# Alignment and quantised feed-forward on one core: weight rounding and context split taken off GpSimd, the left flag made in the walk

## Chip, cores and metric

One core of one Trainium2 chip runs the whole program. The metric is device microseconds of one execution, the median of several runs.

## What is computed

For each of 8 sequences, `x` (512 tokens of 512) is normalised; the 77 context rows are aligned to the 512 tokens by dynamic time warping over their Euclidean distances, and each context row is added to the tokens that it is aligned with. A quantised feed-forward layer follows: weights rounded to int8 per row, activations to uint8 with one step size for the whole tensor.

```python
D = sqrt(max(aa + bb - 2 * context @ tokens.T, 0))      # 77 x 512 for each sequence
R[i, j] = D[i, j] + min(R[i-1, j], R[i, j-1], R[i-1, j-1])
# walk back from (76, 511): diagonal if it is smallest, else up, else left
x = x + scatter_add(context[i_idx] at j_idx)
q(w) = clip(round(w / s), -128, 127) * s,  s = max(|w| of a row) / 127
x = x + q(relu(q(layernorm(x)) @ q(w1).T + q(b1))) @ q(w2).T + q(b2)
```

## The kernel before

The program is written by hand for each engine, with semaphores. Its stages follow each other.

*Distances* (to about 87 us): tokens are normalised on VectorE, transposed on PE in fp32 and multiplied with the context; ACT takes roots, GpSimd applies a correction (lines 410 to 419). The distances go to DRAM and come back skewed, so that 128 partitions hold 8 sequences times 16 blocks of 33 columns, each block one step behind its left neighbour.

*Fill*: 92 steps (`SK`) on VectorE, lines 776 to 790. A step is a scan along a block's 33 columns (L779), a flag for the diagonal (L782), the minimum that the next step needs (L785), a shuffle that hands the last column to the block on the right (L787), and a flag for the left move (L789). The next scan waits for the shuffle and the minimum.

*Walk*: 92 steps back. In each, one look-up on VectorE (L853) picks, per partition, the table entry at the code where the path stands, and one PE multiply (L1076) hands it to the neighbour block; its result in PSUM is the next look-up's code. Behind each look-up stands one filler instruction: for each chunk of 8 rows (`WB`) three of `way_on` (L804, L809, L813), which turn flags into the look-up table by a scan, and in the other five steps a piece of `w2_max` (L827 to L838), the maxima of W2's rows and their scales.

*Weights*: ACT scales a tile and adds a large constant (L539), which rounds it; GpSimd takes the constant off and writes bf16 (L424, into `wqb`, which lies in `ybuf`); PE transposes it in four pieces (L1064); ACT copies it out of PSUM (L551). W1's 16 tiles go through this at the start of the fill, W2's during the walk: PE has one piece behind each walk multiply from step 31 on.

*Context split*: to gather exactly with bf16 matmuls, the context is split in three bf16 parts HI, MID and LO. ACT rounds (L566, L574), GpSimd subtracts (L430, L437). All of it lies in the walk.

*Path and gather*: codes are cut into pieces (L863 to L868), transposed on PE (L1088), compared with the columns (L878), and each sequence's 0/1 path matrix is made on VectorE for the first (L883) and on GpSimd for the others (L449 to L453). PE multiplies it with the three parts (L1102), VectorE adds the result to x (L896) and takes its statistics.

*Layers*: two matmul stages (L1143, L1180) with the quantisation between them.

The order of the work around the change on PE is: W1 transposes, walk multiplies with W2 pieces between them, code matmuls, gather. On ACT: W1 scaling and copying out, W2 scaling in groups of four tiles as their scales come, with HI and MID between, then the normalised tokens (L589, into `ybuf`). On GpSimd: corrections, roundings and subtractions in turn, paths. The sync queue loads W2 over W1's raw tiles when W1's roundings are done (L339).

## Time and profile before

| | |
|---|---|
| median of 3 runs | 554.92 us (553.67 to 554.93) |
| span of the profiled execution | 546.1 us; no other time of it is on record |
| busy: VectorE | 431.4 us (79%) |
| busy: PE, ACT, GpSimd | 384.2, 301.3, 204.0 us |
| mean granted clock of PE | 0.803; 0.9 to 1.0 to about 75 us, 0.5 in fill and walk |

The span runs from the first to the last instruction. Engines work beside each other, so busy times don't add up to it; a stage costs what its longest chain of dependent instructions costs. PE is TensorE's matmul, PEld its weight load, DVE VectorE, ACT ScalarE, POOL GpSimd. In a timeline a row's second number is its duration, and the bracket says how long the engine had been idle and what ended it. A VectorE instruction may start before the one ahead has ended.

### The profile page before, as it was taken

How to read it: one execution, taken by the hardware profiler on the slowest of the kernel's cores; microseconds unless marked ns; L12 is line 12 of the kernel's file. 1: busy time of each engine (PE TensorE's matmuls, PEld its weight loads, DVE VectorE, ACT ScalarE, POOL GpSimd, SP SyncE). 2: the span in 40 equal slices, each digit the busy share in tenths (PEclk: the TensorE clock that was granted, in tenths of full speed). 3: DMA queues.
4: the chain of work that ended last, by engine and by line, in shares of the span. 5: the costliest groups of instructions: out<-in, count | busy, mean ns of one | idle time of the engine just before them, and what ended most of it. 6: DMA issues, size and time to landing. Idle time of an engine off the chain costs nothing.

```text
span 546.1 us, 6384 instructions
## 1 busy us (share of the span) xinstructions
PE 384.2 (70%) x1807; PEld 191.4 (35%) x1807; DVE 431.4 (79%) x1382; ACT 301.3 (55%) x408; POOL 204.0 (37%) x180
## 2 busy tenths in 40 slices
PE   2988844300022333598965999999998999999875
PEld 2654522100011111335544444444443444444322
DVE  5999985999999998699997359966677777777052
ACT  2655647600005363107778899999997994415050
POOL 2053454300005555044405400000000099999937
PEclk9989985555555555557786899999999999999968
DMA  8988842340000000023342368730002379898924
GB/s 284 359 278 155 168 70 44 134 176 1 1 0 1 0 1 0 2 117 134 134 184 67 145 278 346 307 154 0 0 0 78 95 314 379 310 384 307 365 95 154
DMA packets 33681, 82.19 MB, mean 151 GB/s; under 512 B 15366, under 2 KB 15622, under 8 KB 26742
## 3 DMA queue, kind: packets, MB, share of 16 engines
q1 hardware_dynamic: 33126, 81.90, 42.7%
q14 instruction: 18, 0.15, 0.1%
q8 instruction: 9, 0.15, 0.1%
q10 hardware_dynamic: 528, 0.00, 0.0%
HBM read 45.46 MB, written 36.43 MB: 150 GB/s over the span
## 4 chain that ended last, share of the span: by engine, by line
DVE 38%; PE 24%; DMA 13%; issue 10%; POOL 8%; SPq 4%; ACT 2%; ACTq 0%; POOLq 0%; DVEq 0%
PE bank L1143 21%; DVE big L853 6%; POOL w1q_store L472 5%; DMA cost_dram<-big 4%; DVE big L779 4%; DVE big L896 3%; DVE stats L905 3%; DMA big<-in_x 3%; DVE big L787 2%; DVE part L827 2%; POOL w1q_store L467 2%; DVE big L789 2%; SPq L296 2%; DVE big L813 2%; DVE big L782 2%
## 5 line engine op out<-in xcount | busy, mean ns | idle before, releaser
L1143 PE MATMUL bank<-xq_store,w1q_store 128*128 (+1 forms) x512 | 111.9, 382 | 3.7 <-DVE xq_store L953 3.7
L1180 PE MATMUL bank<-w2q_store,xq_store 128*128 128x512 bf16 x448 | 100.2, 386 | 6.4 <-DVE xq_store L981 6.1
L611 ACT ACTIVATE big<-bank,aff 128x512 f32<-128x512 f32 x128 | 96.8, 797 | 10.3 <-PE bank L1143 2.2
L467 POOL TENSOR_TENSOR w1q_store<-w1q_store,ctx_rows 128x512 f32<-128x512 f32 x32 | 51.4, 1636 | 129.6 <-DMA ctx_rows<-b_dram 128.5
L622 ACT ACTIVATE big<-big,magic,qsc 128x2048 f32<-128x2048 f32 (+1 forms) x35 | 64.8, 1936 | 48.7 <-DMA big<-h_dram 46.0
L1076 PE MATMUL bank<-walked,walk 128*128 128x1 bf16 x91 | 16.9, 186 | 95.8 <-DVE big L853 95.8
L966 DVE TENSOR_REDUCE hmax<-big x30 | 67.3, 2284 | 17.5 <-ACT big L611 17.5
L981 DVE TENSOR_SCALAR xq_store<-big 128x2048 bf16<-128x2048 f32 (+1 forms) x35 | 57.0, 1662 | 25.8 <-ACT big L622 25.8
L1143 PEld LDWEIGHTS bank<-xq_store,w1q_store 128*128 128x128 bf16 x512 | 50.4, 99 | 65.0 <-issue 5.6
L539 ACT ACTIVATE xq_store<-xq_store,magic,wsc 128x512 f32<-128x512 f32 x32 | 24.7, 814 | 78.2 <-DVE wsc L838 71.5
L1180 PEld LDWEIGHTS bank<-w2q_store,xq_store 128*128 128x128 bf16 x448 | 43.9, 99 | 62.5 <-DVE xq_store L981 9.6
L424 POOL TENSOR_SCALAR ybuf<-xq_store 128x512 bf16<-128x512 f32 x32 | 20.8, 654 | 97.1 <-ACT xq_store L539 96.3
L472 POOL TENSOR_TENSOR w1q_store<-w1q_store,ybuf 128x512 f32<-128x512 f32 x31 | 46.7, 1534 | 8.6 <-DVE ybuf L999 8.6
L1076 PEld LDWEIGHTS bank<-walked,walk 128*128 128x128 bf16 x91 | 9.5, 104 | 109.5 <-DVE big L853 109.5
L853 DVE SCALAR_TENSOR_TENSOR big<-codes,bank,big 128x68 f32<-128x68 f32 x91 | 38.2, 420 | 6.6 <-PE bank L1076 6.5
L1064 PE MATMUL bank<-identb,ybuf 128*128 128x128 bf16 x128 | 26.2, 288 | 18.3 <-POOL ybuf L424 18.1
L999 DVE TENSOR_TENSOR ybuf<-bank,ctx_rows 128x512 f32<-128x512 f32 x32 | 21.2, 686 | 18.6 <-POOL w1q_store L472 11.4
L1102 PE MATMUL bank<-xq_store,big 77*128 77x512 bf16 x96 | 32.3, 509 | 2.6 <-DVE big L883 2.3
L1045 PE MATMUL bank<-w2q_store,big 128*77 128x512 f32 x64 | 31.0, 607 | 0.1
L1114 PE MATMUL bank<-ident,ybuf 128*128 128x128 f32 x128 | 25.3, 358 | 7.8 <-ACT ybuf L589 7.5
L779 DVE TENSOR_TENSOR_SCAN big<-big 128x33 f32<-128x33 f32 x92 | 27.3, 296 | 2.5 <-DMA big<-cost_dram 2.5
L589 ACT ACTIVATE ybuf<-big,small 128x512 f32<-128x512 f32 x32 | 24.1, 808 | 7.9 <-DVE small L912 7.9
(135 smaller groups left out, 625.1 us busy)
## 6 DMA issues: line engine op xcount, KB each, us to landing
h_dram<-big SPq DMA_DIRECT2D x16, 1024.0 KB, 3.9
big<-h_dram SPq DMA_DIRECT2D x16, 1024.0 KB, 8.2
x_dram<-big SPq DMA_DIRECT2D x8, 1024.0 KB, 3.9
w1q_store<-x_dram SPq DMA_DIRECT2D x8, 1024.0 KB, 5.3
big<-in_x SPq DMA_DIRECT2D x7, 1024.0 KB, 15.5
out<-w1q_store SPq DMA_DIRECT2D x7, 1024.0 KB, 5.0
xq_store<-in_L_ffn_w SPq DMA_DIRECT2D x2, 2048.0 KB, 15.9
xq_store<-in_L_ffn_w SPq DMA_DIRECT2D x1, 4096.0 KB, 12.7
```

What stands on the lines that cost most here:

```text
L467: g.tensor_tensor(XB[:, odd, q, :], XB[:, odd, q, :], b2row, ALU.add).then_inc(x2_biased, 1)
L472: g.tensor_tensor(XB[:, odd, q, :], XB[:, odd, q, :], ybuf[:, q, :], ALU.add).then_inc(sum_ready, 1)
L611: a.activation(H[:, n % 4, f, :], bank[(f + 4) % 8][:, :], ACT.Relu, bias=aff[:, 1, f:f + 1], scale=aff[:, 0, f:f + 1]).then_inc(hidden_re ...
L622: a.activation(H[:, i % 4, f:f + m, :], H[:, i % 4, f:f + m, :], ID, bias=magic[:, :], scale=qsc[:, 1, 1:2]).then_inc(hidden_scaled, 1)
L779: v.tensor_tensor_scan(row(t + 1, 1, CW), M[:, t * CW:t * CW + CW], COST[:, t * CW:t * CW + CW], row(t + 1, 0, 1), ALU.min, ALU.add).then_ ...
L853: v.scalar_tensor_tensor(out=junk, in0=both, scalar=at, in1=N3[:, t, :].unsqueeze(1).broadcast_to([P, 2, RW]), op0=ALU.is_equal, op1=ALU.m ...
L966: v.tensor_reduce(hmax[:, bass.ds(n + start, 1)], big[:, bass.ds(n * (4 * S), 4 * S)], AX, ALU.max).then_inc(hidden_max, 1)
L981: v.tensor_scalar(HQ[:, i % 2, f:f + m, :], H[:, i % 4, f:f + m, :], MAGIC, 255.0, ALU.subtract, ALU.min).then_inc(hidden_rounded, 1)
L1045: last = t.matmul(d, ctxT[:, k, b * T:b * T + T], YT[:, b % 2, k, :], start=(k == 0), stop=(k == K - 1))
L1102: last = t.matmul(bank[4 + n % 4][:, :], path[b % 2][:, q * P:q * P + P], part_[:, b, :], start=first, stop=(part_ is LO))
L1143: last = t.matmul(bank[(f + 4) % 8][:, :], W1[:, k, f * P:f * P + P], tokens(k), start=(k == 0), stop=(k == K - 1))
L1180: last = t.matmul(bank[4 * odd + q][:, :], HQ[:, odd, f, q * P:q * P + P], W2[:, f, :], start=(f == 0), stop=(f == NF - 1))
```

## The change

GpSimd no longer rounds weights: PE transposes the scaled fp32 tile with the large constant in it, and ACT takes the constant off in its copy out of PSUM. The context split goes to PE: the context times an identity minus the parts so far (a negative identity, `minusb`), summed in PSUM, two sequences at a time; ACT rounds the rests. It stands ahead of W2's weights on ACT and ahead of the walk on PE. The parts lie in `ybuf` (HI), over the context's own rows (LO, MID) and in a spare stretch; the normalised tokens go to `staged` instead of `ybuf`. The left flag is no longer made in each fill step but for a chunk of 8 rows in the walk, as one more filler; the table's second column of codes is the code less a half in place of the code plus 40, so that a maximum in the scan does what a multiply and a sum did, and the scan of a chunk is cut in two. A chunk has four fillers; `w2_max` has four steps of eight, and the three last instructions of a scale share one. The pieces come from three unchained instructions, and the ends are no longer corrected.

```diff
-DIAG = 40.0
+HALF = 0.5
...
-        "codes": np.broadcast_to(np.concatenate([c, c + DIAG]), (P, 2 * RW)).astype(np.float32).copy(),
+        "codes": np.broadcast_to(np.concatenate([c, c - HALF]), (P, 2 * RW)).astype(np.float32).copy(),
...
-            sp.wait_ge(weights_rounded, NF)
+            sp.wait_ge(weights_turned, NF)
...
-            sp.wait_ge(third_part, B)
...
+            g.memset(unmagic[:, :], -MAGIC).then_inc(setup_done, 1)
...
-            g.tensor_copy(codesb[:, :], codes[:, 0:RW]).then_inc(setup_done, 1)
-            pool.wait_ge(setup_done, 8)
+            g.tensor_scalar(codesb[:, :], codes[:, 0:RW], 2.0, 1.0, ALU.mult, ALU.add).then_inc(setup_done, 1)
+            g.tensor_scalar(minusb[:, :], ident[:, :], -1.0, None, ALU.mult).then_inc(setup_done, 1)
+            pool.wait_ge(setup_done, 10)
...
-            for n in range(2 * NF):
-                pool.wait_ge(weights_scaled, n + 1)
-                if n >= 8:
-                    pool.wait_ge(weights_turned, n - 7)
-                g.tensor_scalar(wqb[:, n % 8, :], RAW[:, n % NF, :], -MAGIC, 1.0, ALU.add,
-                                ALU.mult).then_inc(weights_rounded, 1)
-                if n in (NF + 3, NF + 7):
-                    for b in range(n - NF - 3, n - NF + 1):
...
-                        pool.wait_ge(first_part, b + 1)
-                        g.tensor_tensor(ctx_rows[0:T, b, :], ctx_rows[0:T, b, :], HI[:, b, :],
-                                        ALU.subtract).then_inc(first_rest, 1)
-                if n in (NF + 11, NF + 15):
-                    pool.wait_ge(weights_rounded, NF + 12)
-                    for b in range(n - NF - 11, n - NF - 7):
...
-                        pool.wait_ge(second_part, b + 1)
-                        g.tensor_tensor(LO[:, b, :], ctx_rows[0:T, b, :], MID[:, b, :],
-                                        ALU.subtract).then_inc(third_part, 1)
...
-                    if b == 2:
-                        pool.wait_ge(ends_moved, 1)
...
-                src = bank[m % 4][:, 0:256].bitcast(BF16).rearrange("p (k f) -> p k f", k=4)
+                src = bank[m % 4][:, :].rearrange("p (k f) -> p k f", k=4)
...
-                a.activation(dst, src, ID).then_inc(weights_copied, 1)
+                a.activation(dst, src, ID, bias=unmagic[:, :]).then_inc(weights_copied, 1)
...
                     turned(n - 2)
+            for b in range(B):
+                a.activation(HI[:, b, :], ctx_rows[0:T, b, :], ID).then_inc(first_part, 1)
+            for b in range(0, B, 2):
+                for n in range(2):
+                    act.wait_ge(first_rest, b + n + 1)
+                    a.activation(MID[b + n], bank[4 + n][0:T, :], ID).then_inc(second_part, 1)
+                for n in range(2):
+                    act.wait_ge(second_rest, b + n + 1)
+                    a.activation(LO[b + n], bank[4 + n][0:T, :], ID).then_inc(third_part, 1)
...
                         weights(n)
-                if t == 0:
-                    act.wait_ge(weights_rounded, NF + 4)
-                    for b in range(B):
-                        a.activation(HI[:, b, :], ctx_rows[0:T, b, :], ID).then_inc(first_part, 1)
-                else:
+                if t > 0:
                     for n in range(NF + 4 * t - 4, NF + 4 * t):
                         turned(n)
-                if t == 1:
-                    act.wait_ge(weights_rounded, NF + 8)
-                    for b in range(B):
-                        act.wait_ge(first_rest, b + 1)
-                        a.activation(MID[:, b, :], ctx_rows[0:T, b, :], ID).then_inc(second_part, 1)
...
-                    a.activation(ybuf[:, q, :], X[:, b, q, :], ID, bias=small[:, b % 2, 6, q:q + 1],
+                    a.activation(staged[:, q, :], X[:, b, q, :], ID, bias=small[:, b % 2, 6, q:q + 1],
...
-                v.tensor_tensor(L3[:, t, 1:RW], row(t + 1, 0, CW), M[:, t * CW:t * CW + CW],
-                                ALU.is_lt).then_inc(vector_step, 1)
-            chain[0] += 2 * SK
+            chain[0] += SK
             dve.wait_ge(vector_step, chain[0])
...
+            dve.wait_ge(dtw_step, 3 * SK - 1)
             N3 = M.rearrange("p (t j) -> p t j", j=RW)
+            R3 = R.rearrange("p (t j) -> p t j", j=RW)
+            M3 = M[:, 0:SK * CW].rearrange("p (t j) -> p t j", j=CW)
...
                     return
+                h = (a + e) // 2
                 if n == 0:
-                    v.scalar_tensor_tensor(out=F3[:, a:e, 1:RW], in0=F3[:, a:e, 1:RW], scalar=DIAG + 1,
+                    v.tensor_tensor(L3[:, a:e, 1:RW], R3[:, a + 1:e + 1, 0:CW], M3[:, a:e, :],
+                                    ALU.is_lt).then_inc(ways_on, 1)
+                elif n == 1:
+                    v.scalar_tensor_tensor(out=F3[:, a:e, 1:RW], in0=F3[:, a:e, 1:RW], scalar=HALF,
                                            in1=codes[:, 1:RW].unsqueeze(1).broadcast_to([P, e - a, CW]),
                                            op0=ALU.mult, op1=ALU.add).then_inc(ways_on, 1)
-                elif n == 1:
-                    dve.wait_ge(ways_on, 3 * k + 1)
-                    v.scalar_tensor_tensor(out=F3[:, a:e, 1:RW], in0=L3[:, a:e, 1:RW], scalar=0.0,
-                                           in1=F3[:, a:e, 1:RW], op0=ALU.is_equal, op1=ALU.mult).then_inc(ways_on, 1)
                 else:
-                    dve.wait_ge(ways_on, 3 * k + 2)
-                    v.tensor_tensor_scan(M[:, a * RW:e * RW], L[:, a * RW:e * RW], F[:, a * RW:e * RW], OUT,
-                                         ALU.mult, ALU.add).then_inc(ways_on, 1)
+                    lo, hi = (h, e) if n == 2 else (a, h)
+                    dve.wait_ge(ways_on, 4 * k + 2)
+                    v.tensor_tensor_scan(M[:, lo * RW:hi * RW], L[:, lo * RW:hi * RW], F[:, lo * RW:hi * RW], OUT,
+                                         ALU.mult, ALU.max).then_inc(ways_on, 1)
...
-                n, i = j // 11, j % 11
+                n, i = j // 9, j % 9
                 if n >= K:
...
-                elif i == 8:
+                else:
...
-                elif i == 9:
...
-                else:
...
-            for n in range(3):
+            for n in range(4):
...
                 if n % WB == 0:
-                    dve.wait_ge(ways_on, 3 * (n // WB) + 3)
+                    dve.wait_ge(ways_on, 4 * (n // WB) + 4)
                 at = ends[:, 1:2] if n == 0 else bank[6][:, t:t + 1]
...
-                if n % WB < 3:
+                if n % WB < 4:
                     way_on(n // WB + 1, n % WB)
                 else:
-                    w2_max((WB - 3) * (n // WB) + n % WB - 3)
+                    w2_max((WB - 4) * (n // WB) + n % WB - 4)
             dve.wait_ge(looked_up, SK)
-            link(v.tensor_copy(wcodes[:, 0, SK - 1:SK], ends[:, 1:2]))
-            link(v.tensor_copy(wcodes[:, 0, 0:SK - 1], bank[6][:, 0:SK - 1]))
-            link(v.tensor_scalar(wcodes[:, 1, :], wcodes[:, 0, :], DIAG + 0.5, -DIAG, ALU.is_ge, ALU.mult))
-            link(v.tensor_tensor(wcodes[:, 2, :], wcodes[:, 0, :], wcodes[:, 1, :], ALU.add))
-            link(v.tensor_scalar(wcodes[:, 1, :], walked[:, :], DIAG + 0.5, -DIAG - 1, ALU.is_ge, ALU.mult))
-            v.tensor_tensor(wcodes[:, 3, :], walked[:, :], wcodes[:, 1, :], ALU.add).then_inc(pieces_ready, 1)
+            v.tensor_scalar(wcodes[:, 0, SK - 1:SK], ends[:, 1:2], 2.0, None, ALU.mult).then_inc(pieces_ready, 1)
+            v.tensor_scalar(wcodes[:, 0, 0:SK - 1], bank[6][:, 0:SK - 1], 2.0, None, ALU.mult).then_inc(pieces_ready, 1)
+            v.tensor_scalar(wcodes[:, 1, :], walked[:, :], 2.0, 2.0, ALU.mult, ALU.add).then_inc(pieces_ready, 1)
             dve.wait_ge(pieces_turned, 1)
...
-            dve.wait_ge(compared, 2)
-            link(v.tensor_scalar(span[0:T, 0, :], span[0:T, 0, :], -1.0, None, ALU.add))
-            v.tensor_scalar(span[0:T, 1, :], span[0:T, 1, :], 1.0, None, ALU.add).then_inc(ends_moved, 1)
...
                 if k == 0:
-                    pe.wait_ge(weights_rounded, n + 1)
+                    pe.wait_ge(weights_scaled, n + 1)
                     if n == 0:
...
                         pe.wait_ge(weights_copied, n - 3)
-                ins = t.transpose(bank[n % 4][:, 64 * k:64 * k + 64].bitcast(BF16), wqb[:, n % 8, k * P:k * P + P],
-                                  identb[:, :])
+                ins = t.transpose(bank[n % 4][:, k * P:k * P + P], RAW[:, n % NF, k * P:k * P + P], ident[:, :])
                 if k == 3:
...
+            def split_context(b):
...
+                pe.wait_ge(squares_ready, B)
+                for n in range(2):
+                    if b >= 2:
+                        pe.wait_ge(third_part, b + n - 1)
+                    pe.wait_ge(first_part, b + n + 1)
+                    t.matmul(bank[4 + n][0:T, :], ident[0:T, 0:T], ctx_rows[0:T, b + n, :], start=True, stop=False)
+                    t.matmul(bank[4 + n][0:T, :], minusb[0:T, 0:T], HI[:, b + n, :], start=False,
+                             stop=True).then_inc(first_rest, 1)
+                for n in range(2):
+                    pe.wait_ge(second_part, b + n + 1)
+                    t.matmul(bank[4 + n][0:T, :], ident[0:T, 0:T], ctx_rows[0:T, b + n, :], start=True, stop=False)
+                    t.matmul(bank[4 + n][0:T, :], minusb[0:T, 0:T], HI[:, b + n, :], start=False, stop=False)
+                    t.matmul(bank[4 + n][0:T, :], minusb[0:T, 0:T], MID[b + n], start=False,
+                             stop=True).then_inc(second_rest, 1)
...
+            for b in range(0, B, 2):
+                split_context(b)
```

## Rows read from the trace of the kernel before

**Rows 1.** The page: the span, and the chain that ended last, by line.
```profile
span 546.1 us, 6384 instructions
...
PE bank L1143 21%; DVE big L853 6%; POOL w1q_store L472 5%; DMA cost_dram<-big 4%; DVE big L779 4%; DVE big L896 3%; DVE stats L905 3%; DMA big<-in_x 3%; DVE big L787 2%; DVE part L827 2%; POOL w1q_store L467 2%; DVE big L789 2%; SPq L296 2%; DVE big L813 2%; DVE big L782 2%
```
**Rows 2.** Stretches of the span: length, PE, PEld, DVE, ACT, POOL busy, granted clock, DMA.
```profile
122.00:152.00 30.00, 0.00 (x0) 0.00 (x0) 30.00 (x289) 0.00 (x0) 0.00 (x0) 0.50 0.00 1
...
190.00:215.00 25.00, 9.85 (x60) 4.30 (x60) 23.16 (x89) 13.98 (x24) 12.69 (x14) 0.50 0.00 0
```
**Rows 3.** Timeline of VectorE in the fill, undisturbed: start us, us, engine, line, operation.
```profile
130.22 0.28 DVE L779 TENSOR_TENSOR_SCAN big<-big 128x33 f32<-128x33 f32 x1
...
130.66 0.15 DVE L787 STREAM_SHUFFLE big<-big 128x1 f32<-128x1 f32 x1
130.72 0.18 DVE L789 TENSOR_TENSOR big<-big 128x33 f32<-128x33 f32 x1
130.84 0.29 DVE L779 TENSOR_TENSOR_SCAN big<-big 128x33 f32<-128x33 f32 x1
...
135.23 0.28 DVE L779 TENSOR_TENSOR_SCAN big<-big 128x33 f32<-128x33 f32 x1
```
**Rows 4.** Timeline: the fill's first scan, GpSimd beside the fill, the last scan.
```profile
90.88 0.47 DVE L779 TENSOR_TENSOR_SCAN big<-big 128x33 f32<-128x33 f32 x1 [2.52 <-DMA big<-cost_dram]
...
94.22 0.62 POOL L424 TENSOR_SCALAR ybuf<-xq_store 128x512 bf16<-128x512 f32 x1 [0.57 <-ACT xq_store L539]
...
94.30 0.57 DVE L789 TENSOR_TENSOR big<-big 128x33 f32<-128x33 f32 x1
...
152.13 0.29 DVE L779 TENSOR_TENSOR_SCAN big<-big 128x33 f32<-128x33 f32 x1
```
**Rows 5.** Timeline of VectorE at the start of the walk, no weight transposes yet.
```profile
154.37 0.29 DVE L853 SCALAR_TENSOR_TENSOR big<-codes,ends,big 128x68 f32<-128x68 f32 x1
...
154.59 0.43 DVE L804 SCALAR_TENSOR_TENSOR big<-big,codes 128x264 f32<-128x264 f32 x1
...
154.95 0.29 DVE L853 SCALAR_TENSOR_TENSOR big<-codes,bank,big 128x68 f32<-128x68 f32 x1
...
155.76 0.72 DVE L813 TENSOR_TENSOR_SCAN big<-big 128x272 f32<-128x272 f32 x1
...
156.40 0.27 DVE L853 SCALAR_TENSOR_TENSOR big<-codes,bank,big 128x68 f32<-128x68 f32 x1
```
**Rows 6.** Timeline of VectorE at the end of the walk, with weight transposes on PE.
```profile
219.85 0.43 DVE L813 TENSOR_TENSOR_SCAN big<-big 128x136 f32<-128x136 f32 x1
...
220.22 0.29 DVE L853 SCALAR_TENSOR_TENSOR big<-codes,bank,big 128x68 f32<-128x68 f32 x1
...
224.91 0.29 DVE L853 SCALAR_TENSOR_TENSOR big<-codes,bank,big 128x68 f32<-128x68 f32 x1 [0.28 <-PE bank L1076]
```
**Rows 7.** Timeline of the walk while GpSimd subtracts the context.
```profile
212.62 4.88 POOL L437 TENSOR_TENSOR xq_store<-ctx_rows,xq_store 77x512 bf16<-77x512 f32 x4
213.14 1.11 DVE L853 SCALAR_TENSOR_TENSOR big<-codes,bank,big 128x68 f32<-128x68 f32 x1
```
**Rows 8.** Groups by line: count, busy us and mean ns of one, idle before.
```profile
L838 DVE RECIPROCAL wsc<-wsc 128x1 f32<-128x1 f32 x4 | 0.6, 158 | 0.0
```
**Rows 9.** Timeline behind the last look-up.
```profile
225.25 0.16 DVE L863 CAST wcodes<-ends 128x1 bf16<-128x1 f32 x1
...
226.68 2.30 PE L1088 MATMUL bank<-identb,wcodes 128*77 128x8 bf16 x32 [1.25 <-DVE wcodes L868]
```
**Rows 10.** Timeline of PE: six fp32 products of the distances, back to back.
```profile
71.30 2.74 PE L1045 MATMUL bank<-w2q_store,big 128*77 128x512 f32 x6
```
**Rows 11.** Groups by line: fp32 transposes of the normalised tokens, matmul and weight load.
```profile
L1114 PE MATMUL bank<-ident,ybuf 128*128 128x128 f32 x128 | 25.3, 358 | 7.8 <-ACT ybuf L589 7.5
...
L1114 PEld LDWEIGHTS bank<-ident,ybuf 128*128 128x128 f32 x128 | 20.7, 188 | 13.4 <-ACT ybuf L589 12.4 <-issue 0.7
```
**Rows 12.** Timeline of PE: the first 24 products of the gather.
```profile
231.31 10.42 PE L1102 MATMUL bank<-xq_store,big 77*128 77x512 bf16 x24 [2.33 <-DVE big L883]
```

More of the change, by code:

```diff
@@ L149, in build @@
         path = [tail[0:T, 528 + 264 * n:792 + 264 * n].bitcast(BF16) for n in range(2)]
-        HI, MID, LO = [xq_store[0:T, 2048 * n:2048 * n + 2048].bitcast(BF16).rearrange("p (b d) -> p b d", b=B)
-                       for n in range(3)]
+        HI = ybuf[0:T, :, :].rearrange("p n s -> p (n s)").bitcast(BF16).rearrange("p (b d) -> p b d", b=B)
+        first_mid = big[:, 2 * half - 768:2 * half - 256].bitcast(BF16).rearrange("p (b d) -> p b d", b=2)
+        halves = ctx_rows[0:T, :, :].rearrange("p b d -> p (b d)").bitcast(BF16).rearrange("p (b n d) -> p b n d",
+                                                                                           b=B, n=2)
+        LO = [halves[:, b, 0, :] for b in range(B)]
+        MID = [first_mid[0:T, b, :] if b < 2 else halves[:, b - 2, 1, :] for b in range(B)]
+        staged = xq_store[:, 6144:8192].rearrange("p (q d) -> p q d", q=Q)
         RAW = xq_store[:, :].rearrange("p (n s) -> p n s", n=NF)
@@ L232, in build @@
         second_part = sem("second_part")
+        second_rest = sem("second_rest")
         third_part = sem("third_part")
@@ L876, in on_path @@
                     dve.wait_ge(path_ready, b)
-                for n, op in ((0, ALU.is_ge), (1, ALU.is_le)):
+                for n, op in ((0, ALU.is_gt), (1, ALU.is_lt)):
                     ins = v.tensor_tensor(spans[n].rearrange("p (c j) -> p c j", c=C), c3, sp3[n], op)
@@ L1082, in _ @@
                 turn_weights(NF + j // 4, j % 4)
-            pe.wait_ge(pieces_ready, 1)
+            pe.wait_ge(pieces_ready, 3)
             for n in range(2):
                 for c in range(C):
-                    last = t.matmul(bank[7][0:T, n * P + c * B:n * P + c * B + B], wcodes[:, 2 + n, c:c + T],
+                    last = t.matmul(bank[7][0:T, n * P + c * B:n * P + c * B + B], wcodes[:, n, c:c + T],
                                     identb[:, c:c + C * (B - 1) + 1:C], start=True, stop=True)
@@ L1097, in gather @@
                     if n == 0:
-                        pe.wait_ge(squares_ready, B)
+                        pe.wait_ge(third_part, B)
                     if n >= 4:
                         pe.wait_ge(x2_ready, n - 3)
-                    for part_, first in ((HI, True), (MID, False), (LO, False)):
-                        last = t.matmul(bank[4 + n % 4][:, :], path[b % 2][:, q * P:q * P + P], part_[:, b, :],
-                                        start=first, stop=(part_ is LO))
+                    for part_, first in ((HI[:, b, :], True), (MID[b], False), (LO[b], False)):
+                        last = t.matmul(bank[4 + n % 4][:, :], path[b % 2][:, q * P:q * P + P], part_,
+                                        start=first, stop=(part_ is LO[b]))
                     last.then_inc(gathered, 1)
```

12 lines of the change are left out of this document (5 added, 7 removed).

## Prediction

> **What bounds it now.** I read four views in this order. The page first: one core, span 546.1 us, and a chain of waits that, apart from the two matmul layers, goes over VectorE lines of the alignment (the look-up of the walk, L853, alone 6%) [rows 1]. The table of stretches next: in 122 to 152 us only VectorE works (30.00 of 30.00 us; PE, ACT and POOL zero), and in 190 to 215 us, inside the walk, GpSimd works 12.69 of 25 us beside a VectorE that is 93% busy [rows 2]. Then the timeline of the fill of the cost table and of the walk, undisturbed [rows 3, 5, 6] and with GpSimd at work [rows 4, 7]. What to see: the same instruction takes 0.18 us alone and 0.57 us while GpSimd rounds a weight tile (0.62 us), and a look-up of 0.29 us takes 1.11 us while GpSimd subtracts. Both stages are a single chain of dependent VectorE steps, so each such stretch goes straight into the end.
>
> **The fill.** 92 steps, the first scan at 90.88, the last at 152.13: 61.25 us for 91 intervals [rows 4]. Undisturbed, eight steps take 135.23 - 130.22 = 5.01 us, 0.626 each [rows 3], so 91 would take 57.0. The change takes GpSimd's 16 roundings of W1 out of the fill's start and nothing else works there on VectorE's operands: **4.3 us** gained.
>
> The change also takes the left compare (L789) out of each step. I give that **nothing**. The next scan needs the shuffle's result. The shuffle starts at 130.66 and lasts 0.15, ending at 130.81; the scan starts at 130.84 [rows 3]. L789 starts in that gap (130.72) and the scan starts 0.12 behind it, so both explanations fit to 0.01 us: the scan follows L789's slot, or it follows the shuffle's end by 0.03 us. The shuffle stays, so its end stays. Bounds: 0 to 0.12 us a step, 91 x 0.12 = 10.9 us; I take 0 because the 0.03 us from end to start cannot go below zero and is all that would be left to gain.
>
> **Between fill and walk.** Last scan to first look-up is 154.37 - 152.13 = 2.24 us now [rows 4, 5]. After: the scan's 0.28 and 0.04 of wait, the compare of 264 elements (0.36 to the next start, as L804 at 154.59 to the look-up at 154.95), the flag product 0.43 and 0.03 of wait, a half scan at 0.37 to the next start and one at 0.43 + 0.03 (the 136-element scan of rows 6): 1.97 us. **0.3 us** gained.
>
> **The walk.** Look-ups start at 154.37 first and 224.91 last: 70.54 us for 91 intervals [rows 5, 6]. Undisturbed, eight steps take 224.91 - 220.22 = 4.69, 0.586 each [rows 6]; one without a weight transpose beside it takes 0.58 [rows 5]. 91 x 0.586 = 53.3 us. The 17.2 us above this are two things. Eleven of the chunks' scans have 272 elements: the look-up's own 0.22 and then 0.64 from scan to next look-up make 0.86 instead of 0.586 [rows 5], 0.27 x 11 = 3.0 us. The other 14.2 us I put to GpSimd: 16 roundings of W2 and 16 subtractions of the context lie in the walk.
>
> The change takes both away. Half scans have 136 elements; such a one is in the trace (the last chunk): 0.37 to the next look-up, a step of 0.59 [rows 6]. The compare, now a fourth filler of a chunk, has 264 elements like L804 and fits the same slot (0.22 + 0.36 = 0.58). The multiply by the inverted flag (L809) goes in exchange. So no filler of a chunk lengthens a step. What does is the merged end of each W2 scale: three dependent tiny instructions of 0.158 us [rows 8] with two waits of 0.03, behind 0.22 us of look-up, make 0.67 to 0.75 instead of 0.586. Four of these: 0.3 to 0.7, I take 0.5. The walk becomes 53.8 us: **16.7 us** gained. The scale of the last tile group comes one step later in the walk than before (step 71 for 70), and GpSimd's hop between ACT and PE is gone, so the supply of W2 tiles is no tighter.
>
> What this puts elsewhere: the context split becomes 16 fp32 and 24 bf16 matmuls of 512 columns on PE and 24 ACT copies, all ahead of the walk's multiplies in PE's order. An fp32 one took about 0.43 us (six in 2.74) at the full clock [rows 10], an estimate of 0.86 at the half clock that rows 2 show; a bf16 one takes 0.43 there (24 in 10.42) [rows 12]. Sum 13.8 + 10.4 = 24 us, in a stretch where PE and ACT have over 30 us idle [rows 2]: cost zero. Were ACT's copies not overlapped at all, up to ten more microseconds would still fit. W1's fp32 transposes lie beside ACT, which is the bound there; nobody in the fill waits for them. The sync queue's W2 load now waits for PE's 16th transpose instead of GpSimd's 16th rounding, under 1 us later, and its data is first read in the walk, some 50 us on.
>
> **After the walk.** Last look-up to first code matmul is 226.68 - 224.91 = 1.77 us [rows 6, 9]. Six chained instructions become three without links: the first starts 0.34 behind the look-up (225.25) and the third ends at about 0.8. But PE has five transposes left behind its last multiply (four of the last tile and one more), now in fp32: between 0.19 (weight load) and 0.36 us (matmul) each [rows 11], I take 0.27, starting 0.2 before the look-up, so PE is free at about 1.15. **0.6 us** gained (bounds 0.2 and 1.0). The two corrections of the ends (L887, L888) go too, but the fourth gather product of the first batch is paced by PE at 0.43 us a matmul [rows 12], so their end is covered by PE: zero.
>
> **Sum.** 4.3 + 0.3 + 16.7 + 0.6 = 21.9 us. Span 546.1 - 21.9 = 524.2. The profiled execution has only its span on record; the median of the runs, 554.92, stands 8.8 above it. I leave that as it is: 554.92 - 21.9 = **533.0 us**. A measurement of this kernel can tell about 0.3% (1.7 us) from no change.
>
> **Rivals.**
> *A, the forecast:* 531 to 536, chance 0.72.
> *B, the fill's step shrinks by the slot of the compare:* 0.12 x 91 = 10.9 us more, 522.1; half of it 527.5. For it: the scan does start one slot behind L789. Against: it also starts 0.03 behind the shuffle's end [rows 3]. Chance 0.10. The Trainium skill's page "VectorE: DVE Perf Modes", section "Rules for kernel authors", holds that in chained VectorE work the number of instructions counts and not the semaphores; by that the time would be B's. Here L789 is still running (to 130.90) when the scan starts, which that rule does not expect.
> *C, slower: PE becomes the bound of the walk.* Each of 60 walk steps has a transpose between two multiplies in PE's order, now in fp32. Fully exposed, weight load and matmul cost 0.188 + 0.358 = 0.546 us [rows 11], 60 x 0.546 = 32.8: 565.8. It decides from 21.9 / 60 = 0.365 us a step. Against: with bf16 transposes the step is 0.586 as against 0.58 without, so they lie wholly inside VectorE's part [rows 5, 6]. Chance 0.03; a tenth of a microsecond exposed (539) 0.06.
> *D, PE's clock is up when the gather starts,* since fp32 keeps PE busier: of the first 12 gather matmuls' 5.2 us half goes, 530.4. The granted clock was 0.50 throughout the walk [rows 2]. Chance 0.07.
> *E, GpSimd is not what stretches VectorE:* then 4.3 and 14.2 us fall away and 3.4 stay, 551.5. Against it is that every stretched instruction in rows 4 and 7 overlaps a GpSimd one. Chance 0.02.
>
> **Numbers.** The time is A's. The range 527 to 538 takes in A, D, the smaller half of B and most of the partly exposed C, and leaves out about 0.18. Faster by over 0.3%: A, B, D, E and nearly all of partial C, 0.95; within 0.3%: 0.02; slower: 0.03.
>
> **What will show it.** Right: no GpSimd instruction between the last cost correction and the first path product; fill scans 0.626 apart from first to last; look-ups 0.586 apart, no step over 0.75; first look-up to last 54 us; code matmuls about 1.2 us behind the last look-up, held by PE. B would show as scans 0.51 apart, C as look-ups waiting for PE with steps over 0.65 from step 31 on, D as clock 1.0 in the first gather, E as look-ups of 0.8 us with GpSimd idle. The prediction is wrong if a new wait of over 5 us stands anywhere between 85 and 215 us.

## Result, and the profile after

The changed kernel takes 531.99 us (median of 4 runs, 530.05 to 535.58), the kernel before 554.29 in the same comparison: ratio 0.9594, 95% interval 0.955 to 0.9638, 22.3 us faster. 533.0 was forecast. The profiled execution after took 530.72 us with a span of 528.9, so some 1.8 us lie outside a span.

The page after, its span and the chain that ended last, by line (to compare with [rows 1]):
```profile
span 528.9 us, 6331 instructions
...
PE bank L1138 18%; POOL w1q_store L457 5%; DMA cost_dram<-big 5%; DVE big L765 5%; DVE big L836 4%; DVE big L873 3%; DVE stats L882 3%; DMA big<-in_x 3%; DVE big L773 3%; ACT big L597 2%; DVE part L813 2%; POOL w1q_store L452 2%; SPq L301 2%; DMA big<-h_dram 2%; ACT big L608 2%
```
The look-up (L853 before, L836 after) fell from 6 to 4% of the chain; the left compare (L789, 2%) and the chunk scans (before's L813, 2%) are no longer among these rows. The two stretches after, the fill and the walk (columns as in [rows 2]):
```profile
93.00:152.00 59.00, 49.59 (x100) 19.78 (x100) 54.95 (x460) 28.24 (x48) 0.00 (x0) 0.51 0.18 72
152.00:207.00 55.00, 36.80 (x154) 17.08 (x155) 51.26 (x276) 20.44 (x31) 0.00 (x0) 0.50 0.00 1
```
GpSimd has no instruction in either. PE, idle before in 122 to 152 us, now works through most of the fill. The two chains, as instructions of one line (count, shortest/median/longest in ns, first and last start), first those of before, then those of after:
```profile
L779 DVE TENSOR_TENSOR_SCAN big<-big x92: 272/286/685, 90.9 to 152.1; 128x33 f32<-128x33 f32 x92
L853 DVE SCALAR_TENSOR_TENSOR big<-codes,bank,big x91: 268/295/1174, 155.0 to 224.9; 128x68 f32<-128x68 f32 x91
```
```profile
L765 DVE TENSOR_TENSOR_SCAN big<-big x92: 284/286/289, 93.7 to 150.7; 128x33 f32<-128x33 f32 x92
L836 DVE SCALAR_TENSOR_TENSOR big<-codes,bank,big x91: 274/295/296, 153.3 to 206.4; 128x68 f32<-128x68 f32 x91
```
The medians did not move. The longest did: 685 to 289 ns, 1174 to 296. The change made no instruction shorter; it took the stretched ones away. The timeline of VectorE and PE after, at the corners of the stages:
```profile
93.69 0.29 DVE L765 TENSOR_TENSOR_SCAN big<-big 128x33 f32<-128x33 f32 x1 [2.52 <-DMA big<-cost_dram]
...
94.14 0.15 DVE L773 STREAM_SHUFFLE big<-big 128x1 f32<-128x1 f32 x1
94.32 0.28 DVE L765 TENSOR_TENSOR_SCAN big<-big 128x33 f32<-128x33 f32 x1
...
150.67 0.29 DVE L765 TENSOR_TENSOR_SCAN big<-big 128x33 f32<-128x33 f32 x1
...
152.75 0.29 DVE L836 SCALAR_TENSOR_TENSOR big<-codes,ends,big 128x68 f32<-128x68 f32 x1
...
206.26 1.31 PE L1041 MATMUL bank<-ident,xq_store 128*128 128x128 f32 x5
206.44 0.29 DVE L836 SCALAR_TENSOR_TENSOR big<-codes,bank,big 128x68 f32<-128x68 f32 x1 [0.28 <-PE bank L1072]
...
207.01 0.18 DVE L848 TENSOR_SCALAR wcodes<-walked 128x92 bf16<-128x92 bf16 x1
207.37 0.82 PE L1084 MATMUL bank<-identb,wcodes 128*77 128x8 bf16 x10
```
From these and [rows 4, 5, 6, 9], in us:

| stage | before | after | forecast |
|---|---|---|---|
| first to last fill scan | 61.25 | 56.98 | 57.0 |
| last scan to first look-up | 2.24 | 2.08 | 1.97 |
| first to last look-up | 70.54 | 53.69 | 53.8 |
| last look-up to first code matmul | 1.77 | 0.93 | 1.15 |
| sum | 135.80 | 113.68 | 113.9 |

The sum fell by 22.1 us, the two spans only by 17.2. The rest lies outside of these stages. The first fill scan waits for a DMA, and in the fourteen profiled executions of this study it starts anywhere from 90.88 (the one before, the earliest of all) to 98.14 us. From the first code matmul to the end they take 319.2 to 322.0 us; before stands near the short end (319.4), after near the long one (321.5). So the stages are compared below by their own lengths.

### The profile page after: what moved, and what is told of

Same layout as the page of the kernel before. It is cut to its first block, busy times and chain, and to the rows that moved or that the text cites. A ratio compares the mean times of both kernels' runs of the same rounds, so it can differ in the third digit from the quotient of the medians.

```text
span 528.9 us, 6331 instructions
## 1 busy us (share of the span) xinstructions
PE 436.4 (83%) x1842; PEld 210.8 (40%) x1863; DVE 405.5 (77%) x1297; ACT 309.7 (59%) x416; POOL 163.3 (31%) x134
## 4 chain that ended last, share of the span: by engine, by line
DVE 35%; PE 21%; DMA 14%; issue 11%; POOL 8%; ACT 5%; SPq 5%; ACTq 0%; POOLq 0%; DVEq 0%
PE bank L1138 18%; POOL w1q_store L457 5%; DMA cost_dram<-big 5%; DVE big L765 5%; DVE big L836 4%; DVE big L873 3%; DVE stats L882 3%; DMA big<-in_x 3%; DVE big L773 3%; ACT big L597 2%; DVE part L813 2%; POOL w1q_store L452 2%; SPq L301 2%; DMA big<-h_dram 2%; ACT big L608 2%
## 5 line engine op out<-in xcount | busy, mean ns | idle before, releaser
L452 POOL TENSOR_TENSOR w1q_store<-w1q_store,ctx_rows 128x512 f32<-128x512 f32 x32 | 53.0, 1688 | 132.5 <-DMA ctx_rows<-b_dram 130.9
L958 DVE TENSOR_SCALAR xq_store<-big 128x2048 bf16<-128x2048 f32 (+1 forms) x35 | 54.7, 1591 | 27.6 <-ACT big L608 27.5
L438 POOL TENSOR_TENSOR big<-big 77x528 bf16<-77x528 bf16 x7 | 8.3, 1186 | 156.1 <-DVE big L858 132.9
L1041 PE MATMUL bank<-ident,xq_store 128*128 128x128 f32 x128 | 44.0, 429 | 14.1 <-ACT xq_store L524 14.1
L457 POOL TENSOR_TENSOR w1q_store<-w1q_store,ybuf 128x512 f32<-128x512 f32 x31 | 44.7, 1474 | 8.6 <-DVE ybuf L976 8.6
L1109 PE MATMUL bank<-ident,xq_store 128*128 128x128 f32 x128 | 23.7, 325 | 11.9 <-ACT xq_store L575 11.3
L1041 PEld LDWEIGHTS bank<-ident,xq_store 128*128 128x128 f32 x128 | 23.2, 200 | 19.5 <-ACT xq_store L524 19.5
L575 ACT ACTIVATE xq_store<-big,small 128x512 f32<-128x512 f32 x32 | 24.1, 806 | 9.0 <-DVE small L889 9.0
L836 DVE SCALAR_TENSOR_TENSOR big<-codes,bank,big 128x68 f32<-128x68 f32 x91 | 26.7, 294 | 3.4 <-PE bank L1072 3.1
L1007 PE MATMUL bank<-ident,w1q_store 128*128 128x128 f32 x128 | 22.2, 321 | 6.1 <-DVE w1q_store L673 4.8
```

Source lines behind the costliest of these rows:

```text
L452: g.tensor_tensor(XB[:, odd, q, :], XB[:, odd, q, :], b2row, ALU.add).then_inc(x2_biased, 1)
L457: g.tensor_tensor(XB[:, odd, q, :], XB[:, odd, q, :], ybuf[:, q, :], ALU.add).then_inc(sum_ready, 1)
L836: v.scalar_tensor_tensor(out=junk, in0=both, scalar=at, in1=N3[:, t, :].unsqueeze(1).broadcast_to([P, 2, RW]), op0=ALU.is_equal, op1=ALU.m ...
L958: v.tensor_scalar(HQ[:, i % 2, f:f + m, :], H[:, i % 4, f:f + m, :], MAGIC, 255.0, ALU.subtract, ALU.min).then_inc(hidden_rounded, 1)
L1041: ins = t.transpose(bank[n % 4][:, k * P:k * P + P], RAW[:, n % NF, k * P:k * P + P], ident[:, :])
```

## Experiments

The theory: GpSimd's instructions hold up VectorE's, 4.3 us of it in the fill and 14.2 in the walk, and the compare cost nothing in the fill step. First to last fill scan, first to last look-up, and the whole from first scan to first code matmul, in us, for both kernels and the twelve experiments (diffs are against the changed kernel where nothing else is said, with cuts marked by dots):

| kernel | fill | walk | whole |
|---|---|---|---|
| before | 61.25 | 70.54 | 135.80 |
| after | 56.98 | 53.69 | 113.68 |
| e8_gpsimd_part | 56.97 | 55.82 | 116.81 |
| e9_flag_part | 60.38 | 69.99 | 133.24 |
| e1_gpsimd_fill | 60.32 | 53.74 | 117.06 |
| e2_gpsimd_walk | 56.96 | 70.89 | 130.85 |
| e12_short_pool | 56.97 | 59.30 | 119.28 |
| e3_one_slot | 56.97 | 53.69 | 113.62 |
| e4_two_slots | 63.81 | 53.69 | 120.56 |
| e5_whole_scan | 56.98 | 56.14 | 116.08 |
| e11_flag_whole | 60.06 | 70.44 | 133.34 |
| e6_split_longer | 56.96 | 67.83 | 127.80 |
| e7_warm_gather | 56.96 | 53.69 | 113.67 |
| e10_shuffle_first | 55.82 | 53.70 | 112.52 |

**The two parts of the change, each alone.** e8 keeps the flags, scans and codes of before:
```diff
+                v.tensor_tensor(L3[:, t, 1:RW], row(t + 1, 0, CW), M[:, t * CW:t * CW + CW],
+                                ALU.is_lt).then_inc(vector_step, 1)
...
-                    lo, hi = (h, e) if n == 2 else (a, h)
+                    v.tensor_tensor_scan(M[:, a * RW:e * RW], L[:, a * RW:e * RW], F[:, a * RW:e * RW], OUT,
+                                         ALU.mult, ALU.add).then_inc(ways_on, 1)
```


> The GpSimd part of the change alone: weights rounded at their copy-out and the context split on TensorE, with the left flags, the scans and the codes of the kernel before (the compare stands in each fill step again, chunk scans of 272 elements, six dependent code instructions). My theory (GpSimd beside VectorE costs 4.3 us in the fill and 14.2 us in the walk): first to last fill scan 57.0 us, first to last look-up 53.7 + 3.0 = 56.7 us, and the codes as before, so about 532.0 + 3.9 = 536 us. Rival (the compare in the fill step, shorter scans and codes made the gain, not GpSimd): fill near 61.2 us, walk near 70 us, about 552 us.

Measured: 534.67 us, ratio 0.9666 (0.9591 to 0.974); fill 56.97, walk 55.82. The fill's whole gain comes with GpSimd's part, the compare standing in the step as ever. The walk came out 0.9 us under the 56.7 expected: whole scans cost 2.45 us (e5 below) and not 3.0, and e8 lacks the 0.4 us of the merged scale ends.

e9 keeps GpSimd's work of before and takes the rest of the change:
```diff
-                a.activation(dst, src, ID, bias=unmagic[:, :]).then_inc(weights_copied, 1)
+                a.activation(dst, src, ID).then_inc(weights_copied, 1)
...
+                g.tensor_scalar(wqb[:, n % 8, :], RAW[:, n % NF, :], -MAGIC, 1.0, ALU.add,
+                                ALU.mult).then_inc(weights_rounded, 1)
```


> The other part alone: left flag made in the walk, halved scans, the half in the code column and the three short code instructions, with GpSimd working in the alignment as in the kernel before. My theory: fill 61.2 us as before (the compare stood in a free slot of the step), walk 70.5 - 3.0 = 67.5 us, 0.9 us less in the codes, about 554.3 - 3.9 = 550 us. Rival (this part made the gain): fill near 57 us, walk near 54 us, about 533 us.

Measured: 551.59 us, ratio 0.9967 (0.9927 to 1.0006). The trace gives 2.6 us of the 3.9: the codes and the gap at the fill's end as expected, but the walk fell by 0.55 us where 3.0 were expected, and the fill by 0.87 where none was. Both are taken up below.

**GpSimd's work put back without its effect.** To the changed kernel, 16 roundings beside the fill (e1), or 16 roundings and 16 subtractions in the walk (e2), written to a spare region that nobody reads; e2's lines:
```diff
+            for n in range(NF, 2 * NF):
+                pool.wait_ge(weights_scaled, n + 1)
...
+                g.tensor_scalar(spare.bitcast(BF16), X[:, 1, 0, :], -MAGIC, 1.0, ALU.add, ALU.mult).then_inc(dummy_done, 1)
...
+                if n % 4 == 3:
+                    for b in range(4):
...
+                        g.tensor_tensor(spare[0:T].bitcast(BF16), X[0:T, 1, 0, :], X[0:T, 1, 1, :], ALU.subtract).then_inc(dummy_done, 1)
```


> The changed kernel with 16 GpSimd operations added beside the fill: after each W1 tile is scaled, GpSimd rounds 128x512 elements of X into a spare region that nobody reads. No other engine waits for them. My theory: these 16 give the fill its 4.3 us back, 57.0 to 61.3 us from first to last scan (0.27 us each), walk unchanged at 53.7 us, about 536 us. Rival (the gain in the fill came from the compare that left the step): fill stays at 57.0 us, 532 us.

Measured: 535.85 us, ratio 0.9711 (0.9628 to 0.9793); fill 60.32, so 3.3 us where 4.3 were expected. Not all 16 roundings lie in the fill, because the first ones end ahead of its first scan. GpSimd's roundings between the first and the last scan, in the kernel before and in e9 (count, shortest/median/longest in ns, first and last start):
```profile
L424 POOL TENSOR_SCALAR ybuf<-xq_store x11: 619/620/620, 90.7 to 102.5; 128x512 bf16<-128x512 f32 x11
L424 POOL TENSOR_SCALAR ybuf<-xq_store x10: 617/618/689, 98.1 to 108.8; 128x512 bf16<-128x512 f32 x10
```
e1 has ten there, like e9. So e1 pays 0.33 us for each of ten, and the kernel before 0.39 for each of eleven.

> The changed kernel with 32 GpSimd operations added beside the walk: after each W2 tile is scaled, a rounding of 128x512 elements of X into a spare region, and after every fourth of them four subtractions of 77x512 elements into it. Nobody waits for them or reads them. My theory: the walk gets most of its 14.2 us back, 53.7 to about 68 us, the fill stays at 57.0 us, about 546 us. Rival (PE, ACT or the scans made the walk slow before): walk stays within 1 us of 53.7, 532 us.

Measured: 548.63 us, ratio 0.9908 (0.9869 to 0.9948); walk 70.89, 17.2 us back. Timeline of e2's walk, GpSimd's row and VectorE's:
```profile
170.91 5.59 POOL L439 TENSOR_TENSOR big<-big 77x512 bf16<-77x512 f32 x4
...
171.19 1.21 DVE L851 SCALAR_TENSOR_TENSOR big<-codes,bank,big 128x68 f32<-128x68 f32 x1
...
173.84 0.41 DVE L828 TENSOR_REDUCE part<-xq_store 128x1 f32<-128x256 f32 x1
174.20 1.05 DVE L851 SCALAR_TENSOR_TENSOR big<-codes,bank,big 128x68 f32<-128x68 f32 x1
```
PE, ACT and VectorE do there what they do in the changed kernel; only GpSimd is new, and the look-up goes from 0.29 to 1.05 and 1.21 us. That these instructions cost the time is shown, whatever they compute. The reduction between two look-ups keeps its 0.41 us.

**How the price grows.** The same 32 with half the columns (e12, against e2):
```diff
-                g.tensor_scalar(spare.bitcast(BF16), X[:, 1, 0, :], -MAGIC, 1.0, ALU.add, ALU.mult).then_inc(dummy_done, 1)
+                g.tensor_scalar(spare[:, 0:128].bitcast(BF16), X[:, 1, 0, 0:256], -MAGIC, 1.0, ALU.add, ALU.mult).then_inc(dummy_done, 1)
...
-                        g.tensor_tensor(spare[0:T].bitcast(BF16), X[0:T, 1, 0, :], X[0:T, 1, 1, :], ALU.subtract).then_inc(dummy_done, 1)
+                        g.tensor_tensor(spare[0:T, 0:128].bitcast(BF16), X[0:T, 1, 0, 0:256], X[0:T, 1, 1, 0:256], ALU.subtract).then_inc(dummy_done, 1)
```


> The changed kernel with the same 32 added GpSimd operations in the walk, each half as long (256 columns instead of 512; results not used). With 512 columns they cost the walk 17.2 us. If a VectorE instruction is held for as long as the GpSimd operation runs, half the columns cost half or less: walk 53.7 + 3 to 9 = 57 to 63 us. If each operation costs a fixed price, whatever its length: walk near 71 us.

Measured: 532.29 us with only two runs (ratio 0.965, 0.9564 to 0.9737), walk 59.30: 5.6 us instead of 17.2. GpSimd's own instructions, by line, in e12 and then in e2:
```profile
L439 POOL TENSOR_TENSOR big<-big 77x256 bf16<-77x256 f32 x16 | 12.1, 756 | 1.3
L434 POOL TENSOR_SCALAR big<-big 128x256 bf16<-128x256 f32 x16 | 6.7, 416 | 104.4 <-ACT xq_store L539 104.4
```
```profile
L439 POOL TENSOR_TENSOR big<-big 77x512 bf16<-77x512 f32 x16 | 20.7, 1296 | 1.3
L434 POOL TENSOR_SCALAR big<-big 128x512 bf16<-128x512 f32 x16 | 11.1, 692 | 103.7 <-ACT xq_store L539 101.8 <-POOL big L434 1.9
```
31.8 us of GpSimd cost 17.2, 18.8 us cost 5.6. So an instruction of GpSimd has no fixed price, and the price falls faster than its length. The timeline of e12 shows why, beside the look-up of 1.05 us from e2 above:
```profile
166.49 3.43 POOL L439 TENSOR_TENSOR big<-big 77x256 bf16<-77x256 f32 x4
...
168.70 0.50 DVE L851 SCALAR_TENSOR_TENSOR big<-codes,bank,big 128x68 f32<-128x68 f32 x1
```
The median subtraction takes 1.26 us in e2 and 0.72 in e12, 0.54 less, and the look-up beside it is 0.55 us shorter. Over its undisturbed 0.29 us it is held for 0.76 and 0.21 us, both times the subtraction's time less some 0.5 us. That free half microsecond is about the part of the step (0.586 us) in which VectorE waits for PE and runs a reduction; that it is this part which is free is a reading of the trace.

**The compare in the fill step.** One 33-column compare behind the shuffle (e3, the first added line alone), or two (e4, both), results not used:
```diff
                     v.stream_shuffle(row(t + 2, 0, 1), row(t + 1, CW, 1), left).then_inc(dtw_step, 1)
+                v.tensor_tensor(spare[:, 0:0 + CW], row(t + 1, 0, CW), M[:, t * CW:t * CW + CW], ALU.is_lt)
+                v.tensor_tensor(spare[:, 64:64 + CW], row(t + 1, 0, CW), M[:, t * CW:t * CW + CW], ALU.is_lt)
```


> The changed kernel with one 33-column compare added to each of the 91 fill steps behind the shuffle, where the left flag's compare stood before; its result goes to a spare column and is not used. My theory (the step is a chain of scan, minimum, shuffle, and the compare fits between the shuffle and the next scan): steps stay at 0.626 us, fill 57.0 us, time unchanged. Rival (each instruction in the step costs its slot of about 0.12 us): fill 57.0 + 91 x 0.12 = 67.9 us.

> The changed kernel with two such compares in each fill step, results not used. If the gap holds exactly one instruction, the second pushes the next scan by a slot of 0.12 us: steps of about 0.746 us, fill 57.0 + 10.7 = 67.7 us, about 543 us. If VectorE's queue takes short instructions for nothing: fill still 57.0 us. If each costs its slot: 57.0 + 21.8 = 78.8 us.

Measured: with one, fill 56.97 (533.31 us, ratio 0.9634, 0.9556 to 0.9712, two runs); with two, fill 63.81 (538.06 us, ratio 0.972, 0.9641 to 0.9799, two runs), which is none of the three values expected. The first is free, which is e8's answer in another form. The second costs 6.84 / 91 = 0.075 us a step, less than its slot. A step of e4:
```profile
130.64 0.15 DVE L774 STREAM_SHUFFLE big<-big 128x1 f32<-128x1 f32 x1
130.70 0.18 DVE L775 TENSOR_TENSOR big<-big 128x33 f32<-128x33 f32 x1
130.80 0.19 DVE L776 TENSOR_TENSOR big<-big 128x33 f32<-128x33 f32 x1
130.91 0.28 DVE L766 TENSOR_TENSOR_SCAN big<-big 128x33 f32<-128x33 f32 x1
```
From the shuffle's start to the scan's: 0.06 + 0.10 + 0.11 = 0.27 us, as against 94.32 - 94.14 = 0.18 in the changed kernel, where the scan waits for the shuffle's end. The gap holds one such instruction and a part of a second.

**The length of the chunk scans.** The changed kernel with whole scans (e5), and e9 with whole scans (e11):
```diff
-                    lo, hi = (h, e) if n == 2 else (a, h)
...
+                    if n == 3:
+                        return
+                    lo, hi = a, e
...
```


> The changed kernel with each chunk's scan left whole (272 elements in one instruction instead of two of 136). My theory: eleven look-up steps of the walk grow by 0.27 us each, walk 53.7 + 3.0 = 56.7 us, about 535 us. Rival (with GpSimd idle the long scan fits into the walk's idle time): walk 53.7 us, 532 us.

Measured: walk 56.14 (532.84 us with two runs, ratio 0.9626, 0.9545 to 0.9706): 2.45 us, 0.22 for each of eleven scans, where 3.0 were expected.

> The flag part alone, as before with GpSimd working, but each chunk scan whole (272 elements). With GpSimd working the flag part with halved scans walked in 70.0 us, 0.55 less than the kernel before, where 3.0 had been expected of the halving. If the halving is worth its 2.4 us here too and something else in the part gives it back: walk 70.0 + 2.4 = 72.4 us. If a VectorE instruction that meets a GpSimd operation waits that operation out whatever its own length, two short scans meet as much as one long one, and the halving is worth only what falls outside of GpSimd's time: walk 70 to 71 us.

Measured: walk 70.44 (548.56 us, ratio 0.9959, 0.9916 to 1.0003). With GpSimd idle the halving is worth 2.45 us, with GpSimd at work 0.45. The 0.45 says "little" and is no exact size: the fills of e9 and e11, in which nothing differs, are 0.32 us apart. The timeline of e9 shows why it is little, GpSimd's row first:
```profile
177.58 4.62 POOL L430 TENSOR_TENSOR ctx_rows<-ctx_rows,xq_store 77x512 f32<-77x512 f32 x4 [0.75 <-ACT xq_store L564]
...
178.75 1.39 DVE L811 TENSOR_TENSOR_SCAN big<-big 128x136 f32<-128x136 f32 x1
180.06 1.11 DVE L848 SCALAR_TENSOR_TENSOR big<-codes,bank,big 128x68 f32<-128x68 f32 x1
181.10 0.08 DVE L848 DVE_READ_ACCUMULATOR big<-codes,bank,big 128x1 bf16 x1
181.10 0.41 DVE L825 TENSOR_REDUCE part<-xq_store 128x1 f32<-128x256 f32 x1
```
The half scan, 0.43 us alone, takes 1.39, so it is held for 0.96; the longest whole scan of e11 takes 1.69 instead of 0.72 and is held for 0.97, with twice the elements. So two halves can wait twice: in the traces five of e9's half scans were held, for 3.7 us together, and two of e11's whole ones, for 1.4. In e11 the step of the second half has no filler that could wait.

**The cover of the context split.** Twelve more fp32 products behind the split, results not used:
```diff
+            pe.wait_ge(third_part, B)
+            for n in range(12):
+                t.matmul(bank[4][0:T, :], ident[0:T, 0:T], X[0:T, 1, 0, :], start=True, stop=True)
```


> The changed kernel with twelve more fp32 77x512 identity products on TensorE behind the context split, results not used: 12 x 1.71 = 20.5 us more work ahead of the walk's first product. The trace of the changed kernel puts the end of the split at 146.9 us and the walk's first product at 153.1: cover 6 us. By that the first walk product is 14.3 us late and the time rises by about 14 us to 546 us. If the cover were the 30 us that the prediction gave it, the time would not change. If TensorE's queue does other work in that time that also moves, between the two.

Measured: 546.1 us, ratio 0.9895 (0.9859 to 0.9931). Timeline of e6, PE and then the look-up that waited:
```profile
147.51 20.76 PE L1070 MATMUL bank<-big,ident 77*77 77x512 f32 x24 [0.68 <-ACT ctx_rows L552]
168.06 0.21 PE L1075 MATMUL bank<-walked,walk 128*128 128x1 bf16 x1
...
168.32 0.29 DVE L836 SCALAR_TENSOR_TENSOR big<-codes,bank,big 128x68 f32<-128x68 f32 x1 [14.08 <-PE bank L1075]
```
The products ran 20.55 us, 14.1 of it reached the walk, so the cover was 6.4 us.

**Two attempts to go further.** Dense products in PE's wait ahead of the gather, results not used (e7), and the shuffle ahead of the minimum in the fill step (e10):
```diff
+            for n in range(5):
+                t.matmul(bank[5][:, :], identb[:, :], W2[:, 0, :], start=True, stop=True)
```


> The changed kernel with five bf16 128x512 products on TensorE, results not used, in the 2.33 us in which it waits between the code products and the gather. If this dense work raises the granted clock from 0.50 to 1.00, the first 24 gather products take 0.21 instead of 0.43 us each and the gather's first batches end up to 5 us earlier (2 to 5 us gained). If the clock stays at 0.50, nothing changes within 0.5 us. If the five run past the wait, up to 0.5 us is lost.

Measured: 528.93 us, ratio 0.9604 (0.9532 to 0.9675), which can't be told from the changed kernel's 0.9594. Stretches of e7, the products and the gather behind them (columns as in [rows 2]):
```profile
205.33:209.94 4.61, 4.19 (x37) 2.70 (x38) 2.19 (x5) 0.76 (x2) 0.00 (x0) 0.50 0.07 4
209.94:220.00 10.06, 10.06 (x24) 3.48 (x24) 8.05 (x24) 0.20 (x1) 3.93 (x4) 0.50 0.25 104
```
The granted clock stays at 0.50 (1.2 GHz), although PE had been busy 4.19 of 4.61 us and then without a break. Nothing is gained or lost: from the first code matmul to the last gather product both kernels take 53.9 us.

```diff
+                    v.stream_shuffle(row(t + 2, 0, 1), row(t + 1, CW, 1), left).then_inc(dtw_step, 1)
                     v.tensor_tensor(M[:, (t + 1) * CW:(t + 2) * CW], row(t + 1, 1, CW), row(t + 1, 0, CW),
                                     ALU.min).then_inc(dtw_step, 1)
-                    v.stream_shuffle(row(t + 2, 0, 1), row(t + 1, CW, 1), left).then_inc(dtw_step, 1)
```


> The changed kernel with the fill step's shuffle issued ahead of its minimum instead of behind it (nothing else moves). The next scan waits for both. If the wait for the last of the two sets the step, and the minimum ends no earlier as last than the shuffle did, the step grows from 0.626 by up to 0.03 us (+3 us). If the shuffle's longer way to its end was what the scan waited for, the step shrinks to about 0.60 to 0.61 us and the fill by 1.5 to 2.4 us.

Measured: fill 55.82, 0.613 a step, 1.16 us less than after. The time (530.26 us, ratio 0.9595, 0.9531 to 0.9659) is too coarse to show it; as a version faster than the changed kernel it rests on the trace alone. The sign is that of the second branch, in which the scan had waited for the shuffle's end; the size is less than the 1.5 to 2.4 us given there.

## Why the prediction was right, and where it was off

*Fill, 4.3 us:* 4.27. The compare at nothing is shown by e3 and e8, and rival B is out. The Trainium skill's page "VectorE: DVE Perf Modes", section "Rules for kernel authors", was named for B, as holding that the number of chained instructions counts. It agrees in part with e4's second compare (0.075 us of a slot of 0.12) and not with e3's first: in this step instructions begin to count when the gap is full. Where the prediction speaks of 16 roundings in the fill, eleven lay there, so the 4.3 us are the price of eleven. In e9, without the compare, GpSimd's leaving is worth only 3.40 us (60.38 to 56.98), in e1 3.34, in e11 3.08. The 0.87 us between the kernel before and e9 can't be put to the compare with certainty: e9 has ten roundings in its fill and not eleven, at 0.34 each, and e9 and e11 differ by 0.32 with the same code. Whether the compare's leaving is worth anything while GpSimd works stays open.

*Between fill and walk, 0.3 us:* 0.16.

*Walk, 16.7 us:* 16.85. The sum was right, its split was not. The step that failed is "The 17.2 us above this are two things": eleven long scans at 0.27 and GpSimd for the other 14.2, as if the two added up. Alone, GpSimd's part gives 70.54 - 55.82 = 14.72 us and the flag part 0.55; together they give 16.85. The scans' share can be had only once GpSimd is gone, and it is then 2.45 us (e5), 0.22 and not 0.27 a scan. Behind the flag part GpSimd's leaving is worth 69.99 - 53.69 = 16.3 us, and e2, with somewhat longer subtractions (1.30 us as against 4.88 / 4 = 1.22 in [rows 7]), puts 17.2 back, not 14.2. That the sum still came out to 0.15 us is partly luck: the scans' term was 0.55 us too large and GpSimd's 0.5 too small (14.72 in e8). The merged ends of W2's scale, put at 0.5 us, came out at 4 steps of 0.68, 0.4 us. The fp32 transposes stayed hidden, steps of 0.586 with and without them, so rival C is out.

*After the walk, 0.6 us:* 0.84. The five transposes end at 0.26 us each, as taken, but in the trace PE's last weight load and VectorE's third code instruction end at nearly the same time (207.17 and 207.19), and in e9, with bf16 transposes, the codes come 0.79 behind the last look-up. So fp32 costs about 0.13 us here (0.80 in e11 too).

*Context split, zero:* right, but by luck, as its price was much too low and its cover much too large. The failing step is "An fp32 one took about 0.43 us (six in 2.74)". The records came in pairs: the distances' 32 products appear as 64 matmuls, so six rows were three products of 0.91 us. The split after, by line and then at its two ends on PE and ACT:
```profile
L1056 PE MATMUL bank<-ctx_rows,ident 77*77 77x512 f32 x16 | 15.3, 1060 | 1.4 <-ACT ybuf L545 1.4
L1061 PE MATMUL bank<-ctx_rows,ident 77*77 77x512 f32 x16 | 15.3, 1057 | 0.0
```
```profile
108.43 1.96 PE L1056 MATMUL bank<-ctx_rows,ident 77*77 77x512 f32 x2 [1.38 <-ACT ybuf L545]
...
143.46 1.91 PE L1061 MATMUL bank<-ctx_rows,ident 77*77 77x512 f32 x2
145.17 0.63 PE L1062 MATMUL bank<-ybuf,minusb 77*77 77x512 bf16 x1
...
146.26 0.59 ACT L552 ACTIVATE ctx_rows<-bank 77x512 bf16<-77x512 f32 x1 [1.97 <-PE bank L1063]
```
16 products make 32 rows, and one takes 145.17 - 143.46 = 1.71 us at the half clock, not 0.86. The split ran 37.8 us where 24 were forecast (108.43 to 146.23). It stayed hidden because it began 14 us ahead of the stretch that the prediction counted as idle, and by a margin of 6.4 us (e6), not by tens. The Trainium skill's page "FP8 and Floating Point Precision", section "TensorE Precision Notes", gives true fp32 four passes through the array; 1.71 is four times the 0.43 of a bf16 product here, so the trace agrees.

*Rival D* (clock up at the gather) is out, the gather began at 0.50. *Rival E* is out by e1, e2 and e8.

*The span:* the sum was taken from the median, 8.8 us above the profiled span. If 1.8 us lie outside that span too, its execution took 547.9 us and was one of the quickest of the kernel before (547.74 to 557.73 over the whole study), so the median was the better start.

**What holds VectorE.** The traces show which of its instructions are held: look-ups, scans, compares and minima, all with two SBUF inputs. The reductions and shuffles, with one, are not. In the kernel before, the minima, the reductions of 256 elements and the shuffles (shortest/median/longest in ns):
```profile
L785 DVE TENSOR_TENSOR big<-big x91: 179/194/652, 91.4 to 151.8; 128x33 f32<-128x33 f32 x91
L827 DVE TENSOR_REDUCE part<-xq_store x32: 406/414/417, 156.6 to 206.9; 128x1 f32<-128x256 f32 x32
L787 DVE STREAM_SHUFFLE big<-big x91: 144/151/154, 91.5 to 151.9; 128x1 f32<-128x1 f32 x91
```
The Trainium skill's page "SBUF — State Buffer", section "Who interferes with whom", says that a VectorE instruction with two SBUF inputs contends with a GpSimd instruction that reads SBUF, and that the port pair which the two engines share is an exclusive lock. The traces agree: 0.43 us become 1.39 in e9, and in e12 the hold shrinks with GpSimd's duration. That the ports are the cause is the page's account; no run here separates it from another one. A look-up with one SBUF input, which would have tested the rule by itself, was not tried.

## What to carry to other kernels

In a chain of dependent VectorE steps, a GpSimd instruction beside them can cost most of its own duration (0.76 of 1.26 us in e2, but only 0.21 of 0.72 in e12), so look at the longest instruction of a line and not at its median. Put a moved piece of work on an engine's timeline with its start and its end before calling it hidden, and count its rows against the products in the code, as a row can be half of one. Count also how many of the instructions that you take away lie in the stage at all. Gains that share a stall don't add up: the halved scans brought about 0.45 us with GpSimd at work and 2.45 without.
